# Routed graph block on one core: inverse roots by Newton steps on VectorE, first-layer bias added on VectorE

### What is the reference?

```python
def _layernorm(x, axis=-1, eps=1e-05):
    m = jnp.mean(x, axis=axis, keepdims=True)
    v = jnp.var(x, axis=axis, keepdims=True)
    return (x - m) / jnp.sqrt(v + eps)
# x: (64, 128, 128), adj: (64, 128, 128); weight: 128x128
def gnn(x, adj, weight, bias):
    return adj @ (x @ weight) + bias
def ffn(x, Wr, W1s, b1s, W2s, b2s, W1p, b1p, W2p, b2p):    # 8 experts, hidden width 512, 2 chosen
    shared = gelu(x @ W1s + b1s) @ W2s + b2s
    topw, topi = jax.lax.top_k(softmax(x @ Wr), 2)
    topw = topw / jnp.sum(topw, axis=-1, keepdims=True)
    # each token: the two experts of topi, gelu(x @ W1p[e] + b1p[e]) @ W2p[e] + b2p[e], weighted by topw
    return shared + routed
x = x + gnn(_layernorm(x), adj, weight, bias)
x = x + ffn(_layernorm(x), ...)
```

### What does the change do?

From step `POOL_ROOTS` = 4 on, the inverse roots are computed on DVE, on 128x8 values: one shift of the bits, a guess, and three Newton steps of three operations each (11 small operations in all), one between each two of the router's operations. The counting and weighting of the router now stand ahead of the second normalization. The bias of the first layer is loaded to all 128 partitions and added by DVE, which reads PE's product once and leaves the sum in SBUF, from which both halves are then made; ACT makes the high half later in its step. `part_t` of the last stage now lies in the memory of `w16`.

```diff
 def shift_weights(n):     # PE
-    wait(s_w1lo, n)
-    pe.matmul(bank, centering[:, :], w_in[:, n % 2, 0, :], start=True, stop=False)
-    pe.matmul(bank, plus_mean[:, :], b_in[:, n % 2, :], start=False, stop=True).then_inc(s_shift, 1)
+    wait(s_w1sum, n)
+    pe.matmul(bank, centering[:, :], w_in[:, n % 2, 0, :], start=True, stop=True).then_inc(s_shift, 1)
...
+def sum_weights(n):       # DVE
+    dve.wait_ge(s_shift, n + 1)
+    wait(s_w1lo, n)
+    wait(s_w1hi, n)
+    dve.scalar_tensor_tensor(out=w_shift[:, :], in0=b_in[:, n % 2, :], scalar=WS / D, in1=banks[:, 7, :],
+                             op0=ALU.mult, op1=ALU.add).then_inc(s_w1sum, 1)
...
 def step(i, g):           # POOL
+    if i + 1 < POOL_ROOTS:
+        rstd_of_step(i + 1)
     for j in range(J):
-        if j == (3 if i == 3 else 0):
-            rstd_of_step(i + 1)
         scatter(g[3], j)
...
+def guess_root(k):        # DVE; halve_bits(k) before it shifts the bits of veps right by one
+    wait(s_root, root(k, 1))
+    wait(s_adjT, min(k, GROUPS))
+    wait(s_xs, k - 2)
+    dve.tensor_scalar(rstd32[:, norms, :], var_bits[:, norms, :], -1.0, NEGATIVE_GUESS,
+                      ALU.mult, ALU.add).then_inc(s_root, 1)
+def square_root(k, n):
+    wait(s_root, root(k, 2 + 3 * n))
+    dve.scalar_tensor_tensor(out=root_t[:, norms, :], in0=rstd[:, norms, :], scalar=0.5,
+                             in1=rstd[:, norms, :], op0=ALU.mult, op1=ALU.mult).then_inc(s_root, 1)
+def scale_root(k, n):
+    wait(s_root, root(k, 3 + 3 * n))
+    dve.tensor_tensor(root_t[:, norms, :], root_t[:, norms, :], veps[:, norms, :], ALU.mult).then_inc(s_root, 1)
+def better_root(k, n):
+    wait(s_root, root(k, 4 + 3 * n))
+    dve.scalar_tensor_tensor(out=rstd[:, norms, :], in0=root_t[:, norms, :], scalar=-1.5,
+                             in1=rstd[:, norms, :], op0=ALU.add,
+                             op1=ALU.mult).then_inc(s_rstd if n == 2 else s_root, 1)
...
 def step(i, g):           # DVE, all steps but i == 2
     ...
-    pick(g[2])            # top_values, w2_low, top_indices, logit_gap, one_hots
-    normalize2(g[1])
-    both_picks(g[2])
+    top_values(g[2])
+    halve_bits(k)
+    top_indices(g[2])
+    guess_root(k)
+    logit_gap(g[2])
+    square_root(k, 0)
+    one_hots(g[2])
+    scale_root(k, 0)
+    if i - 1 in WEIGHT_STEPS:
+        sum_weights(WEIGHT_STEPS.index(i - 1))
+    better_root(k, 0)
+    both_picks(g[2])
+    square_root(k, 1)
+    if i - 2 in WEIGHT_STEPS[1:]:
+        w2_low(WEIGHT_STEPS.index(i - 2))
+    scale_root(k, 1)
+    add_to_seen(g[2])
+    better_root(k, 1)
+    router_weights(g[2])
+    square_root(k, 2)
+    scale_root(k, 2)
+    better_root(k, 2)
+    normalize2(g[1])
     if i - 1 in WEIGHT_STEPS:
         w1_low(WEIGHT_STEPS.index(i - 1))
     x_low(g[1])
-    router_weights(g[2])
-    add_to_seen(g[2])
```

More of the change, by code:

```diff
@@ L48 @@
 WEIGHT_STEPS = (2, 4, 6, 7, 9, 11, 12, 14, 16)
+POOL_ROOTS = 4
+ROOT_STEPS = 10
+NEGATIVE_GUESS = float(0x5F3759DF - (1 << 31))
 X_LOADS = ((0, 1), (1, 2), (2, 4), (4, 8), (8, 16))
@@ L116, in build @@
         centering = sb("centering", [128, 128])
-        plus_mean = sb("plus_mean", [1, 128])
         bias_gain = sb("bias_gain", [64, 128], F16)
@@ L132, in build @@
         w_in = sb("w_in", [128, 2, 2, F])
-        b_in = sb("b_in", [1, 2, F])
+        b_in = sb("b_in", [128, 2, F])
+        w_shift = sb("w_shift", [128, F])
         wr_in = sb("wr_in", [128, EXPERTS])
@@ L141, in build @@
         zT = sb("zT", [128, J, NODES])
+        var_bits, root_t = sb("var_bits", [128, 2, J], I32), sb("root_t", [128, 2, J])
         x2 = sb("x2", [128, GRAPHS, D])
@@ L175, in build @@
         y = sb("y", [128, 2, 2, D])
-        part_t = sb("part_t", [128, SLOTS, RANKS, BLOCK, D])
+        veps32, rstd32 = veps[:, :, :].bitcast(I32), rstd[:, :, :].bitcast(I32)
         row32 = row[:, :, :, :, :].bitcast(I32)
@@ L192, in build @@
         w2_t32 = w2_t[:, :, :].bitcast(F32)
+        part_t = w16[:, 0:2 * SLOTS * RANKS * BLOCK * D].bitcast(F32).rearrange("p (s r q d) -> p s r q d", s=SLOTS, r=RANKS, d=D)
         w_words, w2_words = w16[:, :].bitcast(I32), w2_t[:, :, :].bitcast(I32)
@@ L210, in build @@
         s_out = sem("out_stored")
+        s_root = sem("root_steps")
         s_apart, s_gap_zero = sem("waits_apart"), sem("gap_zeroed")
-        (s_zero, s_rows_zero, s_cpool, s_pad, s_shift, s_w1hi, s_w1lo, s_w2hi, s_w2lo, s_wr_shift,
+        (s_zero, s_rows_zero, s_cpool, s_pad, s_shift, s_w1sum, s_w1hi, s_w1lo, s_w2hi, s_w2lo, s_wr_shift,
          s_wr_hi, s_wr_lo, s_gb_scaled, s_gb_hi, s_gb_lo, s_b2_scaled, s_b2_hi, s_b2_lo) = (sem(n) for n in (
-             "zeroed", "bias_rows_zeroed", "pool_constants", "padding_ready", "w1_shift", "w1_high", "w1_low", "w2_high",
+             "zeroed", "bias_rows_zeroed", "pool_constants", "padding_ready", "w1_shift", "w1_sum", "w1_high", "w1_low", "w2_high",
              "w2_low", "wr_shift_s", "wr_high", "wr_low", "gb_scaled", "gb_high", "gb_low",
@@ L286, in load_weights @@
             def load_weights(n):
-                wait(s_shift, n - 1)
+                wait(s_w1sum, n - 1)
                 wait(s_w2hi, n - 2)
@@ L292, in load_weights @@
                 first, bias, second = (w1s, b1s, w2s) if e == SHARED else (w1p[e], b1p[e], w2p[e])
-                sp.dma_start(b_in[:, n % 2, :], bias.rearrange("(a n) -> a n", a=1)).then_inc(s_w_in[n % 2], 16)
+                sp.dma_start(b_in[:, n % 2, :], bias.rearrange("(a n) -> a n", a=1).to_broadcast([128, F])).then_inc(s_w_in[n % 2], 16)
                 sp.dma_start(w_in[:, n % 2, 0, :], first).then_inc(s_w_in[n % 2], 16)
@@ L428, in _ @@
             pool.memset(centering[:, :], -WS / D)
-            pool.memset(plus_mean[:, :], WS / D)
             pool.memset(bias_gain[:, :], 1.0 / BS)
@@ L542, in w1_high @@
                 at = SPLIT_ORDER[n] * WSPAN
-                act.wait_ge(s_shift, n + 1)
-                act.activation(w16[:, at:at + F], banks[:, 7, :], ACT.Copy).then_inc(s_w1hi, 1)
+                act.wait_ge(s_w1sum, n + 1)
+                act.activation(w16[:, at:at + F], w_shift[:, :], ACT.Copy).then_inc(s_w1hi, 1)
             def gelu(g, u):
@@ L622, in step @@
                     high_router()
-                if i - 1 in WEIGHT_STEPS:
-                    w1_high(WEIGHT_STEPS.index(i - 1))
                 if i != 2:
@@ L632, in step @@
                 copy_zT(g[0])
+                if i - 1 in WEIGHT_STEPS:
+                    w1_high(WEIGHT_STEPS.index(i - 1))
                 gelu(g[4], 3)
@@ L953, in w1_low @@
                 dve.wait_ge(s_w1hi, n + 1)
-                dve.tensor_tensor(w16[:, at + F:at + 2 * F], banks[:, 7, :], w16[:, at:at + F],
+                dve.tensor_tensor(w16[:, at + F:at + 2 * F], w_shift[:, :], w16[:, at:at + F],
                                   ALU.subtract).then_inc(s_w1lo, 1)
@@ L1053, in moments_of_x2, with root, halve_bits @@
                 last.then_inc(s_mom2, 1)
+            def root(k, n):
+                return ROOT_STEPS * (k - POOL_ROOTS) + n
+            def halve_bits(k):
+                if not POOL_ROOTS <= k < GROUPS + 2:
+                    return
+                norms = norms_of_step(k)
+                wait(s_veps, k + 1)
+                dve.tensor_scalar(var_bits[:, norms, :], veps32[:, norms, :], 1, None,
+                                  ALU.logical_shift_right).then_inc(s_root, 1)
+            def guess_root(k):
+                if not POOL_ROOTS <= k < GROUPS + 2:
+                    return
+                norms = norms_of_step(k)
+                wait(s_root, root(k, 1))
[4 more added lines that the diff above has]
+            def square_root(k, n):
+                if not POOL_ROOTS <= k < GROUPS + 2:
+                    return
+                norms = norms_of_step(k)
+                wait(s_root, root(k, 2 + 3 * n))
+                dve.scalar_tensor_tensor(out=root_t[:, norms, :], in0=rstd[:, norms, :], scalar=0.5,
+                                         in1=rstd[:, norms, :], op0=ALU.mult, op1=ALU.mult).then_inc(s_root, 1)
+            def scale_root(k, n):
+                if not POOL_ROOTS <= k < GROUPS + 2:
+                    return
+                norms = norms_of_step(k)
+                wait(s_root, root(k, 3 + 3 * n))
+                dve.tensor_tensor(root_t[:, norms, :], root_t[:, norms, :], veps[:, norms, :], ALU.mult).then_inc(s_root, 1)
+            def better_root(k, n):
+                if not POOL_ROOTS <= k < GROUPS + 2:
+                    return
+                norms = norms_of_step(k)
+                wait(s_root, root(k, 4 + 3 * n))
+                dve.scalar_tensor_tensor(out=rstd[:, norms, :], in0=root_t[:, norms, :], scalar=-1.5,
+                                         in1=rstd[:, norms, :], op0=ALU.add,
+                                         op1=ALU.mult).then_inc(s_rstd if n == 2 else s_root, 1)
             def normalize2(g):
@@ L1164, in step @@
```

(23 more changed lines are left out.)

### What did one profiled run look like?

One profiled execution on the slowest core, in us unless ns is written; L12 is line 12 of the kernel. 1 busy time (PEld: TensorE's weight loads), 2 busy tenths in 40 slices (PEclk: granted clock), 3 DMA queues, 4 the chain that ended last, 5 costly groups with the idle time before them and its releaser, 6 DMA issues.

```text
span 504.0 us, 15115 instructions
## 1 busy us (share of the span) xinstructions
PE 419.4 (83%) x4337; PEld 339.9 (67%) x4338; DVE 300.6 (60%) x1049; ACT 323.9 (64%) x672; POOL 341.8 (68%) x409
## 2 busy tenths in 40 slices
PE   4676998999999999985998999999999998993000
PEld 3554676586766776864887888888888887882000
DVE  3565666476665756612666677777676776662432
ACT  2444656365654655513999899999999998893000
POOL 7164878687877777770677577777767776685564
PEclk9996999799998999995999999999999999997555
DMA  8636232143322431243455555656565655641998
GB/s 219 183 94 196 70 106 69 59 118 96 110 65 66 152 99 49 85 160 110 145 182 193 173 188 188 192 187 201 188 197 198 200 188 164 210 158 42 322 377 300
DMA packets 63760, 79.35 MB, mean 157 GB/s; under 512 B 8317, under 2 KB 43521, under 8 KB 63722
## 3 DMA queue, kind: packets, MB, share of 16 engines
q1 hardware_dynamic: 46634, 56.84, 35.7%
q0 software_dynamic: 8640, 17.84, 10.7%
q10 hardware_dynamic: 8448, 4.20, 2.8%
HBM read 31.56 MB, written 24.02 MB: 110 GB/s over the span
## 4 chain that ended last, share of the span: by engine, by line
PE 31%; POOL 26%; issue 21%; DMA 8%; SPq 4%; ACT 3%; DVE 2%; POOLq 1%; ACTq 0%; DVEq 0%
POOL routed_parts L498 13%; PE banks L741 7%; POOL routed_rows L479 7%; PE banks L723 6%; DMA part_t<-routed_parts 4%; DMA rows<-routed_rows 3%; PE banks L777 3%; PE banks L889 2%; PE banks L761 2%; POOL meta L506 2%; PE banks L702 2%; PE banks L701 2%; POOL rstd L470 2%; SPq L342 1%; POOL part_t L513 1%
## 5 line engine op out<-in xcount | busy, mean ns | idle before, releaser
L498 POOL DMA_INDIRECT routed_parts<-y,meta x142 | 139.6, 983 | 73.4 <-issue 51.6
L479 POOL DMA_INDIRECT routed_rows<-row,slots x128 | 126.3, 987 | 37.4 <-issue 33.8
L1233 DVE SCALAR_TENSOR_TENSOR h<-h 128x512 f16<-128x512 f32 x142 | 99.2, 699 | 50.0 <-ACT h L654 47.8
L889 PE MATMUL banks<-xT,w 128*128 128x256 f16 x852 | 118.6, 277 | 3.7 <-ACT h L651 1.1
L904 PE MATMUL banks<-w_t,h 128*128 128x128 f16 x1704 | 106.9, 219 | 1.3 <-DVE h L1233 1.3
L904 PEld LDWEIGHTS banks<-w_t,h 128*128 128x128 f16 x1704 | 100.9, 98 | 3.4 <-DVE h L1233 1.5
L651 ACT ACTIVATE h<-banks 128x512 f32<-128x512 f32 x142 | 83.1, 585 | 26.1 <-PE banks L889 22.4
L654 ACT ACTIVATE h<-h 128x512 f16<-128x512 f32 x142 | 89.5, 630 | 5.0
L889 PEld LDWEIGHTS banks<-xT,w 128*128 x852 | 74.9, 99 | 19.4 <-issue 7.8
L741 PEld LDWEIGHTS banks<-w_s,h_s 128*128 128x128 f32 x512 | 64.9, 195 | 14.0 <-issue 9.7
L741 PE MATMUL banks<-w_s,h_s 128*128 128x128 f32 x512 | 69.6, 284 | 0.0
(11 more groups left out here) (116 smaller groups left out, 461.2 us busy)
## 6 DMA issues: line engine op xcount, KB each, us to landing
w_t<-w SPq DMA_DIRECT2D x71, 320.0 KB
rows<-routed_rows SPq DMA_DIRECT2D x71, 130.0 KB
part_t<-routed_parts SPq DMA_DIRECT2D x32, 256.0 KB, 4.6
adj_t<-in_adj SPq DMA_DIRECT2D x16, 256.0 KB
out<-x ACTq DMA_DIRECT2D x16, 256.0 KB, 5.2
routed_parts<-y,meta POOLq DMA_INDIRECT x142
w_in<-in_L_ffn_W1p SPq DMA_DIRECT2D x8, 256.0 KB
w_in<-in_L_ffn_W2p SPq DMA_DIRECT2D x8, 256.0 KB
```

The source lines that it names most:

```text
L479: pool.indirect_dma_start(routed, bass.IndirectOffsetOnAxis(ap=slots[:, g.slot3, r, j:j + 1], axis=0), row[:, g.slot3, j, r, :], None).the ...
L498: pool.indirect_dma_start(parts, bass.IndirectOffsetOnAxis(ap=meta32[:, t2.slot4, a, 1:2], axis=0), y[:, t2.slot, a, :], None).then_inc(s_ ...
L889: mm = pe.matmul(banks[:, 4 + u, v * TILE:(v + 1) * TILE], w16_at(at, 0, a, 2 * u + v), xT[:, t0.slot, b, 0:TILE], start=m == 0, stop=m == 2)
L1233: dve.scalar_tensor_tensor(out=h16[:, t0.slot, 1, u, :], in0=h[:, u, :], scalar=HS, in1=h16[:, t0.slot, 0, u, :], op0=ALU.mult, op1=ALU.su ...
```

### How long did it take before?

| what | value |
|---|---|
| median of 3 runs (lowest to highest) | 500.15 us (497.67 to 505.69) |
| the profiled execution: its own time / its span | 505.74 us / 504.0 us |
| PE busy | 419.4 us (83%) |
| POOL busy | 341.8 us (68%) |
| ACT busy | 323.9 us (64%) |
| DVE busy | 300.6 us (60%) |
| chain that ended last, by engine | PE 31%, POOL 26%, issue 21%, DMA 8%, SP queue 4%, ACT 3%, DVE 2% |

### Faster or slower?

Run time went down by 3.4%.

The kernel after takes 484.58 us (median of 4 runs, 482.9 to 484.89); the kernel before took 502.13 us in its runs (497.67 to 505.69). The ratio is 0.9659, with a 95% interval of 0.9612 to 0.9706: 17 us less. The profiled execution of after took 484.6 us with a span of 482.8 us. The one of before lies 3.6 us above its kernel's median, so the spans differ by 21.2 us, a little more than the times do.

A forecast was written before the change was run, and what follows sets the result against it. The prediction took GpSimd to bound the group steps, with TensorE close behind and the limit afterwards. A gain of 18 us, up to 3 us more in the tail, less 3 to 5 us of waits, gave 483 us (475 to 495, 8 in 10).

The forecast's parts named there:

- GpSimd set the mean of the steps, at 12.0 to 12.3 us: Group steps before the change: eight scatters and one pow on GpSimd, about 12.0 us with gaps, were said to set the mean.
- about 25 us of pows would come off GpSimd: In the group steps, 14 pows of 1.8 us each, gaps included, were to be removed from GpSimd.
- TensorE becomes the limit at 10.95 us a step, against 12.0 to 12.3: Group steps after the change: TensorE needs 10.5 us, some 11.4 with weights; 1.2 us saved in about 15 steps, 18 us.
- TensorE runs ahead in light steps and GpSimd's backlog takes it back: Group steps before: TensorE gains a lead in steps without weights and later loses it to GpSimd's backlog; no separate size given.
- The bias products as 11.1 us of TensorE: In the weight steps, removing the bias products was to take 11.1 us in all off TensorE.
- A tail shorter by up to 3 us: At the end of the group steps, the backlog of scatters was to shrink, saving up to 3 us more.
- 3 to 5 us come back as waits through VectorE: Between logits and second normalization, added VectorE operations (2.0 us a step, 0.7 in a weight step) cost 3 to 5 us.
- The way to the other side: A ring through VectorE, TensorE and ScalarE sets each step at 12.7 us or more, about 507 us; slower by over 2%: 0.07.

### Why was the prediction right, and what it missed?

The main cause of the gain of 17 us is that two engines with nearly the same load per step were both relieved. Before, GpSimd needed about 11.8 us a step (eight scatters of 1.26 us and a pow) and TensorE 11.6 (10.46, or 12.39 with weights, in the mix of the ten full steps), plus two stalls of 8.4 us together. Relieving one leaves the other. With the roots back on GpSimd, the bias still on VectorE, the kernel took 499.3 us; with the bias product back on TensorE, the roots still on VectorE, 493.6 us; with both changes 484.6 us, from 502.1. Alone they give about 3 and 8 us, together 17.

- **That GpSimd set the mean of the steps, at 12.0 to 12.3 us: only half right.** Its work without a gap is 11.82 us a step, but the ten full steps of before took 12.47 us, which is TensorE's own 11.62 and the two stalls. Moving one operation in VectorE's order, with GpSimd's work untouched, took the kernel before from 503.4 to 496.4 us; then the pows followed each other every 11.82 us. So GpSimd was a floor that lay some 8 us below, and not yet the pace. For the rest of the gain the floor had to go: a pow on GpSimd whose result nobody reads, added to the kernel after, took the time back to 499.0 us. There the work counts, and not a wait for its result.
- **That about 25 us of pows would come off GpSimd: right.** It is 14 times 1.74 us, 24.4 us.
- **That TensorE becomes the limit at 10.95 us a step, against 12.0 to 12.3: right, and near in size.** It was 10.86 against 12.47, and TensorE was busy 108.3 of the 108.6 us of ten steps. The prediction took 1.2 us off each of 15 steps, 18 us. It was 1.6 us in ten steps, 16.1 us, and nothing in the first six, which fill the pipeline. And 8.4 of the 16.1 us were the two stalls, which the sum didn't have. That the misses cancelled was luck.
- **That TensorE runs ahead in light steps and GpSimd's backlog takes it back: right in kind, but incomplete.** The prediction gave no stall a place of its own. Two steps of before took 18.1 and 15.1 us. In both TensorE waited (2.06 and 0.78 us) for the low half of the weights, which VectorE made only behind the normalization, and the granted clock then fell to the 1.2 GHz level (0.52 over 6 us in the first, 0.53 over 3.6 us in the second). Only a part of the first wait was the pow's: with the roots on VectorE and the bias on TensorE there were still 0.99 us in each pair, and steps of 13.8 us, without a fall of the clock, and 15.1 us, with one. The waits went away with the bias change: by the order of the code the sum now empties the bank ahead of the normalization, and the trace shows TensorE waiting for no weights in the full steps. Making the low half ahead of the normalization in the kernel before, and nothing else, gave 496.4 us; in the kernel with the roots on VectorE and the product on TensorE it gave 488.4 instead of 493.6 us. So a part of what the bias change brought is order and not the product taken off TensorE: in the traces 3.9 of 12.0 us in the ten full steps. By the medians it is 5.2 of 9.0 us, but 2.3 us of what the order gave lie ahead of these steps, and the kernel after doesn't have them.
- **The bias products as 11.1 us of TensorE: near in size, but made up otherwise.** A weight step fell from 12.39 to 11.14 us, 1.25 us: the product's 1.05 us to the start of the next one, and 0.20 us in the two beside it (0.95 and 1.00 us from start to start before, 0.86 and 0.89 now). Another 0.18 us came in the light steps that follow, whose logits no longer wait for a copy on ScalarE, since the high half now comes later in its order. The page "FP8 and Floating Point Precision" of the Trainium skill (TensorE Precision Notes) says that a true FP32 product makes 4 passes through the array. The trace agrees: a float32 product of 512 columns took 1.02 us, three float16 ones 0.81 us together, about 0.27 each.
- **A tail shorter by up to 3 us: right, with 3.3 us.** From the last graph product to the last scatter it was 36.9 us and became 33.6. The page "Perfetto Trace Analysis" of the Trainium skill (DMA Instruction — SWDGE (GPSIMD)) says that the profiled window of such a DMA is the making of its descriptors and not the moving of the data. The trace agrees: the scatters show 0.96 us each, while their rows land a median of 2.5 us after issue. This is why the scatters count as GpSimd's work here.
- **That 3 to 5 us come back as waits through VectorE: about right in size, wrong in place.** Leaving out six of the eleven operations gave 2.5 us (482.1 us, and an interval that overlaps). 1.8 of the 2.6 us in the trace lie before the seventh step. In the full steps, where the prediction saw the ring through VectorE, TensorE and ScalarE close, the six operations cost 0.6 us. The prediction read VectorE's load from one window of 12 us, busy 9.2, and made it 11 afterwards; over the ten steps it was 7.9 us a step before and is 9.5 of 10.9 us after, so the ring stays just inside TensorE's step.

The way to the other side, a ring of 12.7 us a step and 507 us in total, didn't come about: the longest full step is 11.45 us.

### What carries over to other kernels?

When two engines stand within a few per cent of each other in a pipeline's step, work out the step for each of them, and expect the two reliefs to give more together than the sum of each alone: here 17 us against 3 and 8. Work on an engine counts in its total even when nobody waits for its result, and buffers hide that until the end of the stage. Look step by step for the few long ones: here two steps of ten held 8.4 of 16.1 us, and one operation moved in an engine's order took the waits away.

### What did the runs show of the hardware?

A pow of 128x8 values takes 1.67 us on GpSimd; eleven VectorE operations on the same values take about 0.17 us each, 1.9 us in sum, so the move isn't a saving of work but of the place where it is done. An indirect scatter of 128 rows holds GpSimd for 0.96 us and 0.30 us of issue, the same in every kernel here. After a wait of TensorE of 2.06 us for the weights its clock was granted at 0.52 of full speed from 87.6 to 93.6 us, so that a product that began 2.4 us late made a step 5.7 us too long. A wait of 0.99 us was followed by the lower clock in one step and by the full one in another, in the same execution.
